# First attention: output rows of three batches quantised inside the group loop, those of the last batch behind it

**Profiler page.** How to read it: one execution, slowest core, us unless ns; L and a number is a source line. 1 busy time by engine, 2 the same in 40 slices (tenths; PEclk the granted TensorE clock), 3 DMA queues, 4 the chain that set the end, 5 groups by cost and what they waited for, 6 DMA issues and landing times. The chain is left out here.

```text
span 1287.9 us, 22855 instructions
## 1 busy us (share of the span) xinstructions
PE 1169.9 (91%) x8092; PEld 1030.4 (80%) x8094; DVE 918.8 (71%) x2553; ACT 737.8 (57%) x1825; POOL 532.4 (41%) x725
## 2 busy tenths in 40 slices
PE   4798578999699999969999999999898999999998
PEld 2666357888578878869999999999897788888887
DVE  7798755845567877678888888888896545444544
ACT  2488353333288878666777777777575333333332
POOL 0565241222056455464567565566443221222221
PEclk9899789999789999979999999999898999999999
DMA  7000011221010000113114213123220333333231
GB/s 301 2 1 2 28 48 55 82 79 45 17 72 1 2 1 2 34 36 112 38 38 131 60 38 107 38 50 66 47 59 1 107 115 115 115 115 109 97 111 62
DMA packets 32064, 81.69 MB, mean 63 GB/s; under 512 B 5448, under 2 KB 9160, under 8 KB 30672
## 3 DMA queue, kind: packets, MB, share of 16 engines
q1 hardware_dynamic: 31952, 80.24, 20.1%
HBM read 60.13 MB, written 1.21 MB: 48 GB/s over the span
## 5 line engine op out<-in xcount | busy, mean ns | idle before, releaser
L1058 POOL TENSOR_TENSOR f_w_lo<-f_stage,f_w_hi 128x768 fp32r<-128x768 f32 x49 | 93.4, 1906 | 322.0 <-ACT f_w_hi L1084 322.0
L1714 POOL TENSOR_TENSOR ga_prob<-ga_prob,ga_rinv 128x128 f32<-128x128 f32 (+1 forms) x256 | 121.3, 511 | 111.4 <-DVE ga_rinv L1869 111.4
L1128 ACT ACTIVATE f_act_hi<-bank 128x512 fp32r<-128x512 f32 x98 | 58.7, 599 | 174.4 <-DVE bank L1233 174.4
L84 PE MATMUL bank<-f_h_hi,f_w_hi 128*128 128x512 f32 x392 | 155.0, 395 | 0.0
L85 PE MATMUL bank<-f_h_lo,f_w_hi 128*128 128x512 f32 x392 | 154.5, 394 | 0.0
L86 PE MATMUL bank<-f_h_hi,f_w_lo 128*128 128x512 f32 x392 | 153.8, 392 | 0.0
L1229 DVE TENSOR_TENSOR f_silu_weighted<-bank,f_wb 128x512 f32<-128x512 f32 x96 | 66.3, 691 | 114.7 <-ACT bank L1120 112.6
L1782 ACT ACTIVATE ga_prob<-ga_prob,ga_nmax 128x128 f32<-128x128 f32 (+1 forms) x256 | 113.4, 444 | 20.7 <-DVE ga_nmax L91 20.7
L1721 POOL TENSOR_TENSOR ga_swap<-ga_swap,ga_sin 128x512 f32<-128x512 f32 (+1 forms) x80 | 97.4, 1229 | 47.6 <-DMA ga_swap<-ga_raw 47.0
L84 PE MATMUL bank<-f_w_hi,f_act_hi 128*128 128x256 f32 x392 | 111.0, 283 | 4.8 <-DVE f_act_lo L1235 4.8
L1235 DVE TENSOR_TENSOR f_act_lo<-bank,f_act_hi 128x512 fp32r<-128x512 f32 x98 | 67.8, 692 | 65.2 <-ACT f_act_hi L1128 65.2
(11 more groups left out here) (342 smaller groups left out, 3876.0 us busy)
## 6 DMA issues: line engine op xcount, KB each, us to landing
f_wb<-f_w_rows SPq DMA_DIRECT2D x40, 512.0 KB, 4.0
f_stage<-in_f_weights SPq DMA_DIRECT2D x49, 384.0 KB, 3.0
ga_swap<-ga_raw SPq DMA_DIRECT2D x128, 128.0 KB, 2.3
ga_stage_wo<-in_ga_wo SPq DMA_DIRECT2D x4, 1024.0 KB, 7.6
ga_stage_w<-in_ga_w SPq DMA_DIRECT2D x2, 1408.0 KB, 6.1
ga_stage_w<-in_ga_w SPq DMA_DIRECT2D x2, 1152.0 KB, 5.9
la_wo<-in_la_wo SPq DMA_DIRECT2D x1, 2048.0 KB, 14.8
ga_swap<-ga_raw SPq DMA_DIRECT2D x32, 64.0 KB, 2.0
```

The source lines that it names most:

```text
L84: pe.matmul(out, ah, bh, start=start, stop=False, skip_group_check=True)
L1058: pool.tensor_tensor(w_lo[j][:], stage[j][:], w_hi[j][:].bitcast(F32), ALU.subtract).then_inc(s_lo, 1)
L1128: act.activation(act_hi[c][:], UP[c][:], ACT.Copy).then_inc(s_ahi, 1)
L1714: pool.tensor_tensor(prob[:, h, cols], prob[:, h, cols], rinv[:, h, t:t + 1].broadcast_to([P, cols.stop - cols.start]), ALU.mult).then_inc ...
```

**Old kernel.**

| what | value |
|---|---|
| median of 3 runs | 1288.65 us (1286.52 to 1289.13) |
| profiled execution, its own time | 1289.74 us |
| its span in the trace | 1287.9 us |
| attention loop in the trace | to 139.86 us |
| closing block in the trace, first to last instruction of VectorE | 140.41 to 155.54 us |
| VectorE busy in 140.3 to 150.8 us | 8.11 of 10.50 us |
| TensorE, ScalarE, GpSimd busy there | 2.92, 1.84, 0.00 us |
| VectorE, ScalarE, GpSimd busy in 74.3 to 96.5 us (in the loop) | 20.15, 19.52, 13.32 of 22.20 us |

**Reference program.**

```python
def _dyn_quant(x):
    s = jnp.maximum(jnp.max(jnp.abs(x), axis=-1, keepdims=True) / 127.0, EPS)
    q = jnp.clip(jnp.round(x / s), -127.0, 127.0)
    return (q, s)
def _w8a8_linear(x, w, b):
    qx, sx = _dyn_quant(x)
    qw, sw = _quant_weight(w)
    y = jnp.einsum('bnc,oc->bno', qx, qw) * (sx * sw[:, 0])
    return y + b
...
scores = jnp.einsum('bhnd,bhld->bhnl', q, k) * inv_sqrt_d + mask[:, None]
attn = jax.nn.softmax(scores, axis=-1)
o = jnp.einsum('bhnl,bhld->bhnd', attn, v)
o = o.transpose(0, 2, 1, 3).reshape(B, N, C)
return _w8a8_linear(o, wo, bo)
```

**Change tried.** The buffers of the quantisation move from the closing block to the whole stage, and the chain is cut into three functions, each for one batch. In the loop VectorE takes the maxima of a finished batch at the start of the next batch's first step, and scale and reciprocal at the start of the second step; GpSimd forms the whole rows behind its work for the fourth group (n = 7, 11, 15). The last batch's three functions run on VectorE in the closing block. `turn_rows` now waits for two batches ready, then for four.

```diff
+        o_scale, o_inv = sb("o_scale", [P, NT]), sb("o_inv", [P, NT])
+        o_work, o_whole = sb("o_work", [P, 2, D]), sb("o_whole", [P, NT, D], BF16)
...
+        def o_maxima(dve, b):
+            t = slice(2 * b, 2 * b + 2)
+            dve.wait_ge(s_done, NG0 * (b + 1))
+            dve.tensor_reduce(o_scale[:, t], o_tok[:, t, :], AX_X, ALU.max, apply_absolute_value=True).then_inc(s_om, 1)
+
+        def o_scales(dve, b):
+            t = slice(2 * b, 2 * b + 2)
+            dve.wait_ge(s_om, b + 1)
+            dve.tensor_scalar(o_scale[:, t], o_scale[:, t], 1.0 / QMAX, QEPS, ALU.mult, ALU.max).then_inc(s_os, 1)
+            dve.wait_ge(s_os, b + 1)
+            dve.reciprocal(o_inv[:, t], o_scale[:, t]).then_inc(s_oi, 1)
+
+        def o_whole_rows(eng, b):
+            eng.wait_ge(s_oi, b + 1)
+            for i in range(2):
+                eng.tensor_scalar(o_work[:, i, :], o_tok[:, 2 * b + i, :], o_inv[:, 2 * b + i:2 * b + i + 1], QMAX,
+                                  ALU.mult, ALU.min).then_inc(s_ow, 1)
+            eng.wait_ge(s_ow, 3 * b + 2)
+            eng.tensor_scalar(o_work[:], o_work[:], -QMAX, MAGIC, ALU.max, ALU.add).then_inc(s_ow, 1)
+            eng.wait_ge(s_ow, 3 * b + 3)
+            eng.tensor_scalar(o_whole[:, 2 * b:2 * b + 2, :], o_work[:], MAGIC, None, ALU.subtract).then_inc(s_oq, 1)
...
-                pe.wait_ge(quant.ready, min(n + 1, quant.parts))
+                pe.wait_ge(ready[0], ready[1][n])
...
                     out_bias(pool, n)
+                    if n >= 7 and n % NG0 == 3:
+                        o_whole_rows(pool, n // NG0 - 1)
                 pool.wait_ge(s_xb, GROUPS)
+                pool.wait_ge(s_oq, B - 1)
...
                 def step(cur, nxt, edge, renew):
+                    if cur.outer and cur.inner == 0:
+                        o_maxima(dve, cur.outer - 1)
+                    if cur.outer and cur.inner == 1:
+                        o_scales(dve, cur.outer - 1)
                     maxima(nxt.n, nxt.outer)
...
-            oquant = Quant(env, "qa_oq", fin, NT, 2)
...
-                oquant.run(dve, o_tok[:])
+                o_maxima(dve, B - 1)
+                o_scales(dve, B - 1)
+                o_whole_rows(dve, B - 1)
...
-                turn_rows(pe, oquant, s_oTp)
+                turn_rows(pe, o_whole, (s_oq, (2, B)), s_oTp)
```

More of the change, by code:

```diff
@@ L250, in quantised_attention @@
         s_mask = sem("mask_loaded")
+        o_scale, o_inv = sb("o_scale", [P, NT]), sb("o_inv", [P, NT])
+        o_work, o_whole = sb("o_work", [P, 2, D]), sb("o_whole", [P, NT, D], BF16)
+        s_om, s_os, s_oi = sem("o_maxima"), sem("o_scales"), sem("o_inverses")
+        s_ow, s_oq = sem("o_step"), sem("o_whole_ready")
+        def o_maxima(dve, b):
[17 more added lines that the diff above has]
+            eng.tensor_scalar(o_whole[:, 2 * b:2 * b + 2, :], o_work[:], MAGIC, None, ALU.subtract).then_inc(s_oq, 1)
         qd, kd = sb("qd", [P, 2, HG0, 4, HD0], F32R), sb("kd", [P, 2, HG0, 4, HD0], F32R)
@@ L255, in quantised_attention @@
         s_T, s_o = sem("qk_T_in_psum"), sem("oT_in_psum")
+        s_done = sem("o_ready")
         twice = lambda v: v.rearrange("p (h d) -> p h d", h=HG0).unsqueeze(2).broadcast_to([P, HG0, 2, HD0])
@@ L277, in quantised_attention, with turn_rows @@
         half_banks = lambda t: bank[4 + t // 2 % 4][:, (t % 2) * D:(t % 2 + 1) * D]
-        def turn_rows(pe, quant, done, banks=bank[0:2]):
+        def turn_rows(pe, whole, ready, done, banks=bank[0:2]):
             for n in range(2):
-                pe.wait_ge(quant.ready, min(n + 1, quant.parts))
+                pe.wait_ge(ready[0], ready[1][n])
                 v = banks[n][:].bitcast(BF16).rearrange("p (k t m) -> p k t m", k=KD, t=4)
@@ L285, in turn_rows @@
                     for t in range(4):
-                        last = pe.transpose(v[:, k, t, :], quant.whole[:, 4 * n + t, k * P:(k + 1) * P], env.ident_bf[:])
+                        last = pe.transpose(v[:, k, t, :], whole[:, 4 * n + t, k * P:(k + 1) * P], env.ident_bf[:])
                 last.then_inc(done, 1)
@@ L436, in _ @@
                 keys_values(range(0, 4))
-                turn_rows(pe, xquant, s_xTp, bank[6:8])
+                turn_rows(pe, xquant.whole, (xquant.ready, (1, 1)), s_xTp, bank[6:8])
                 pe.wait_ge(s_ones, 1)
@@ L473, in quantised_attention @@
             s_pT, s_pTa, s_pTv = sem("pT_in_psum"), sem("pT_copied_by_scalar"), sem("pT_copied_by_vector")
-            s_oc, s_oT, s_done = sem("oT_copied"), sem("o_in_psum"), sem("o_ready")
+            s_oc, s_oT = sem("oT_copied"), sem("o_in_psum")
             s_xb = sem("output_bias_added")
@@ L685, in _ @@
             def _(dve):
-                oquant.run(dve, o_tok[:])
+                o_maxima(dve, B - 1)
+                o_scales(dve, B - 1)
+                o_whole_rows(dve, B - 1)
                 for t in range(NT):
                     dve.wait_ge(s_y, t // 2 * 2 + 2)
-                    dve.scalar_tensor_tensor(y[:, t, :], half_banks(t), oquant.scale[:, t:t + 1], w_rows[:, 1, :],
+                    dve.scalar_tensor_tensor(y[:, t, :], half_banks(t), o_scale[:, t:t + 1], w_rows[:, 1, :],
                                              ALU.mult, ALU.mult).then_inc(s_ys, 1)
```

**Effect.** The kernel needs nearly the same time, 0.3% more.

The changed kernel takes 1291.78 us, against 1287.36 us for the kernel before (medians of 19 runs each); the ratio is 1.003, with a 95% interval of 1.0017 to 1.0044. It is slower, by 2.2 to 5.7 us.

The account below looks back on a forecast made before the run. VectorE alone was taken to set the end behind the attention loop. The sum -5.8 + 0.75 (reductions) + 1.2 (GpSimd hold-ups) + 0.5 (ripples) = -3.35 gave 1285.3 us, between 1282.6 and 1287.6.

Parts of the forecast that it names:

- 5.8 us off the path behind the loop: Closing block: VectorE's quantisation chain shrinks to 2.5 us, ready at 142.95 instead of 148.86; first turn and copy fit beside it.
- VectorE's reductions: Attention loop: each in-loop reduction, about 0.65 us with its wait, pushes maxima and exponentials by 0.25 us; three batches make 0.75.
- hold-ups by GpSimd: Loop: excess of some 0.9 us delays the next turn for batches 0 and 1, charged 0.6 each, 1.2 together.
- ripples: An allowance of 0.5 us added to the loop's cost, not itemised further.
- the price of GpSimd's instructions: Loop: four new instructions per batch, between cast and tensor-tensors, cost 2.0 to 4.2 us, say 3.1.
- The room: Loop: GpSimd idles 2.24 us per group and TensorE has 0.3 us of slack to absorb the new instructions.
- scales and reciprocals: Loop, VectorE: scale and reciprocal, 0.4 us, fit the next gap after the reduction.
- the third batch on GpSimd: End of the loop: no turn stands behind this batch, so its GpSimd instructions were charged no delay.
- The way to slower: Loop: GpSimd's instructions cost twice the tensor-tensors, 8.4 us; two groups stretch by 6 us each, giving 1295.8; slower had 0.06.

**Why the prediction was wrong.**

The forecast was 1285.3 us, between 1282.6 and 1287.6 and 3.35 us faster than before: 5.8 us off the path behind the loop, less 0.75 for VectorE's reductions in it, 1.2 for hold-ups by GpSimd and 0.5 for ripples. The kernel took 1291.78 us: the direction came out wrong.

**The main cause.** GpSimd's four instructions per batch stand in a row ahead of the parts that TensorE needs for its next turn (transposition) of queries and keys, and they take 5.72 us where GpSimd has 2.24 us to spare in a group. For two of the three batches TensorE waits 3.94 and 3.93 us, and the group is stretched by 5.82 and 5.22 us; the loop as a whole becomes 11.66 us longer, against 5.45 us gained behind it. Put into the kernel before by themselves, these instructions made it 0.75% slower (ratio 1.0075, interval 1.0057 to 1.0094), and its loop 9.86 us longer. Spread over the groups, with all else of the change kept, they made no long group, the loop was 0.69 us longer than before, and the kernel was 0.46% faster than before (ratio 0.9954, interval 0.9939 to 0.9970).

**The step that failed** was the price of GpSimd's instructions and what hangs on it. With no tensor-scalar of GpSimd in the trace, the prediction set the four between a cast and the tensor-tensors of the same width, "2.0 to 4.2 us, say 3.1". The low end does not follow from the cast: it is 128 columns wide, and the four instructions have 1536 columns, which at the cast's 0.296 us per 128 would be 3.6 us, an estimate if its time goes by columns. They took 5.72 us, above the whole bracket: 1.15 us for a row of 256 where a tensor-tensor of that width took 0.73, and 1.93 and 1.50 us for 512 columns where it took 1.35. One input tensor instead of two did not make them cheaper; the second operation made them dearer, 1.93 us against 1.49 for one. In the Trainium skill, "GPSIMD Engine Reference", § 4.1 Engine selection, elementwise work is given to VectorE, which this trace bears out: VectorE does the same 512 columns in 0.43 us. The section calls GpSimd's one-input operations roughly line-rate; the 1.49 us for one operation on one input, dearer than a two-input tensor-tensor, do not agree, and the measurement decides.

The room was mis-sized as well, by less: the prediction gave it as 2.24 us of GpSimd's idle time and 0.3 us of slack on TensorE, but in the kernel before the parts are ready only 2.05 us ahead of the turn. With the gaps around them the four put the parts off by 6.0 us (6.41 us from the bias to the first cast, where 0.40 is usual), and 6.0 less 2.05 is the wait.

**A term was missing behind it.** The prediction took a wait of TensorE for no more than its length. But in the first wait TensorE's granted clock fell to 0.50 (1.2 of 2.4 GHz), and the 16 transposes behind it took 3.63 us where they took 2.36 before. In a run with 23 extra transposes of the identity at the start of that wait, the clock stayed at 1.00, the 16 took 1.94 us, and the first long group shrank by 2.25 us, to 3.56 us above a normal one. So there some 3.6 us are the queue and 2.2 us the clock. At the second hold-up, after a wait of 3.93 us, the clock was still 1.00 when the turn ran and fell to 0.51 under the transposes, which took 3.47 us; there the same extra transposes did not hold the clock up, so its part is not shown by a run. If the queue's part is 3.56 us there too, 1.7 of the 5.22 us are the clock (an estimate). In the Trainium skill, "TensorE: Matmul & The Clock Gate", § HAM oscillation, the same is told of waits for DMA: a wait lowers the clock, and the next work starts cold. The trace agrees at the first wait, which is for GpSimd; at the second the work began at 1.00 and the clock fell under it.

**The reductions in the loop** were charged 0.25 us each; with only VectorE's part kept in the loop, the loop became 0.60 us longer for all three, scales and reciprocals included. But with GpSimd's instructions in place two of them fall into the groups behind the hold-ups. With GpSimd's instructions alone such a group ran in 5.18 us and gave 0.5 us back; with a reduction in it, it took 5.89. So the two parts of the change together cost 11.66 us in the loop, 1.2 more than the 9.86 of GpSimd's alone and the 0.60, and 1.0 of that is this lost give-back. That scales and reciprocals fit VectorE's next gap was right: with VectorE's part alone the groups that hold them took 5.7 us.

**Behind the loop** 5.8 us were forecast and 5.45 measured. Of the difference, 0.33 us is the third batch on GpSimd, charged nothing because no turn follows it: its last instruction ended at 151.11, after the last store at 150.81, and VectorE's chain began 0.88 instead of 0.55 us later. With the instructions spread it began after 0.55 us, and the gain was 5.79 us. That 5.8 was so near is partly luck: the prediction's own times, 148.86 and 142.95, are 5.91 apart, and the chain took 2.66 us where it estimated 2.5.

**The sum** at the next stage's first instruction: 11.66 - 5.45, less 0.15 for a quicker scaling of the rows, is 6.06 us later than before, counted from the first store. The whole kernel is 2.2 to 5.7 us slower. What lies between was not pursued; from the next stage's first statistics to the end all six kernels of this case run the same code, and their traces took 1126.7 to 1133.5 us for it, so it differs by more than the gap.

The way to slower was named in the prediction, by the same mechanism, but at twice the price of tensor-tensors, 8.4 us, where 1.4 times was enough, since at the first hold-up the lowered clock adds 2.25 us to the queue's 3.56. A slower kernel got 6 chances in 100, far too few for a price that no row carried.

**What to carry to other kernels.**

An engine's idle time per period is the room for one insertion per period, not a sum to be spent at once: the same four instructions cost 9.86 us of loop in a row, and one by one 0.09 us (83.14 us with them, 83.05 without). Where a change gives an engine an instruction that no row of the profile prices, allow for the dear end, and ask what stands behind it in that engine's queue. A wait that emptied TensorE for 3.9 us slowed what came behind it in this loop, so its price was not its length alone.

**What the runs showed of the hardware.**

- A tensor-scalar of GpSimd on 512 columns takes 1.49 to 1.50 us with one operation and 1.93 us with two, with a float or a bfloat16 result alike; with two operations and a scalar per partition, 256 columns take 1.15 us. VectorE takes 0.43 us for the 512 columns with either.
- TensorE's clock fell to 0.50 in a wait of 3.94 us; at another, of 3.93 us, it stayed at 1.00 through the wait and fell to 0.51 under the work behind it. With 2.17 us of transposes at the start of a wait of nearly the same length it stayed at 1.00 once and fell to 0.51 the other time.
